# Second FFN of an adaLN block: gate multiplied into the down weights, expert outputs added straight into x, shared experts in one PSUM group, and the last routing in twelve parts

### What does this kernel compute?

```python
h = _layernorm(x) * (1 + cb) + sb
x = x + gb * ffn(h)          # gb: one value per batch and feature, |gb| >= 0.25

def ffn(x):
    topk_idx, tw = _route(x)            # 4 of 16 experts per token, in 2 of 4 groups
    combine = (one_hot(topk_idx) * tw[..., None]).sum(1)
    h = einsum('td,edf->etf', x, gate_w)     # F = 128
    u = einsum('td,edf->etf', x, up_w)
    y = einsum('etf,efd->etd', silu(h) * u, down_w)
    routed = einsum('etd,te->td', y, combine)
    sh = silu(x @ sh_gate_w) * (x @ sh_up_w) @ sh_down_w   # 2 shared experts' width
    return routed + sh
```

### Which lines change?

- **Gate in the down weights.** For batch 1, VectorE multiplies `wd` by 64 and by the gate in five pieces (four experts each, the last two) into a scratch buffer (`dx`), ScalarE copies each piece to f16 as high half, and VectorE subtracts for the low half. The pieces stand in slots 41 to 46, and the one instruction of 2304 on ScalarE and the two of 1152 on VectorE are gone.
- **Adds into x.** `add_expert` adds to x itself; the gate product and the addition at a chunk's end (L1467, L1472 on `ysb`) are gone from the second FFN, and the store waits for the last add.
- **First FFN's gate** becomes the scale of ScalarE's copy, from a column `gcol` that six 128x1 instructions on VectorE build at step 11; at a chunk's end VectorE has one instruction in place of two.
- **Shared experts in one group.** Expert 16's down product is not formed in its own step; in expert 17's step 24 matmuls add both up in one bank, and VectorE adds once. A chunk has ADDS = 17 adds. HELD is 4 in place of 3.
- **Routing in twelve parts.** Each of the six parts is cut in two. For all but the last routing both halves stand where the part stood. The last routing of batch 1 has one part after steps t = 6, 10, 14, ... 50.

```diff
-HELD = 3
+HELD = 4
...
-DOWN_HIGH_AT = CHUNKS_BEFORE[BLK] + 3
+DOWN_AT = CHUNKS_BEFORE[BLK] + 1
+ADDS = E + 1
+LATE_STEPS = 5 + ROUTE_PARTS
+SPREAD_PARTS = {6 + 4 * n: n for n in range(FINE * ROUTE_PARTS)}
...
+        def adds_before(d):
+
+            n = d - (NB - 1) * STEPS
+            return ADDS * (n // EX) + min(n % EX, E)
...
-            return bank[6 if smooth(s) else s % 2]
+            return bank[6 if smooth(s) else adds_before(s) % 2]
...
-                if n == DOWN_HIGH_AT and b + 1 == NB:
-
+                if 0 <= n - DOWN_AT < DOWN_PIECES and b + 1 == NB:
+
+                    q = n - DOWN_AT
+                    lot, held = down_piece(q)
                     act.wait_ge(probs_turned, NCH * b + CHUNKS_BEFORE[BLK - 1])
-                    act.wait_ge(wd_loaded, 32)
-                    act.mul(wd_high, wd[:, :, :], W_UP).then_inc(wd_high_ready, 1)
+                    act.wait_ge(wd_scaled, q + 1)
+                    act.copy(wd_high[:, lot, :], held).then_inc(wd_high_ready, 1)
...
-                    act.copy(ysb[:, :], bank[6][:, :]).then_inc(y_copied, 1)
+                    act.activation(ysb[:, :], bank[6][:, :], ACT.Copy, scale=gcol[:, 0:1]).then_inc(y_copied, 1)
...
-                    if n >= 2:
-
-                        pe.wait_ge(expert_added, n - 1)
-                    for k in range(PER):
-                        last = pair(down_bank(d)[:, k * P:(k + 1) * P],
-                                    [gp[:, n % HELD, h, k * P:(k + 1) * P] for h in range(2)],
-                                    [half_of[:, d % EX, :] for half_of in (wd_high, wd_low)])
-                    last.then_inc(down_made, 1)
+                    if d % EX != E:
+                        if adds_before(d) >= 2:
+
+                            pe.wait_ge(expert_added, adds_before(d) - 1)
+                        both = (d - 1, d) if d % EX > E else (d,)
+                        for k in range(PER):
+                            for at in both:
+                                last = pair(down_bank(d)[:, k * P:(k + 1) * P],
+                                            [gp[:, (at - (NB - 1) * STEPS) % HELD, h, k * P:(k + 1) * P] for h in range(2)],
+                                            [half_of[:, at % EX, :] for half_of in (wd_high, wd_low)],
+                                            start=at == both[0], stop=at == d)
+                        last.then_inc(down_made, len(both))
...
+                        gate = gbc[:, b, 1:2, :].broadcast_to([P, lot.stop - lot.start, P])
+                        dve.scalar_tensor_tensor(out=held, in0=wd[:, lot, :], scalar=W_UP, in1=gate,
+                                                 op0=ALU.mult, op1=ALU.mult).then_inc(wd_scaled, 1)
+                    if 0 <= q - 1 < DOWN_PIECES:
+                        lot, held = down_piece(q - 1)
+                        dve.wait_ge(wd_high_ready, q)
+                        dve.tensor_tensor(wd_low[:, lot, :], held, wd_high[:, lot, :], ALU.subtract)\
+                           .then_inc(wd_ready, 1)
...
-            def output(f, src):
-
-                dve.tensor_tensor(scaled[:, :, :], src[:, :].rearrange("p (k d) -> p k d", d=P),
-                                  gbc[:, f // CH, 1:2, :].broadcast_to([P, PER, P]), ALU.mult)\
-                   .then_inc(out_scaled, 1)
-                dve.wait_ge(out_scaled, f + 1)
+            def output(f):
+
+                dve.wait_ge(y_turned, f + 1)
                 o = x[:, f * PER:(f + 1) * PER, :]
-                dve.tensor_tensor(o, o, scaled[:, :, :], ALU.add).then_inc(out_ready, 1)
+                dve.tensor_tensor(o, o, bank[6][:, :].rearrange("p (k d) -> p k d", d=P), ALU.add).then_inc(out_ready, 1)
...
-                    own = scaled[:, k, :]
-                    weight = comb[:, c * PER + k, e:e + 1] if e < E else 1 / (G_UP * W_UP)
+                    own = x[:, f * PER + k, :]
+                    weight = comb[:, f % CH * PER + k, e:e + 1] if e < E else 1 / (G_UP * W_UP)
+                    last = dve.scalar_tensor_tensor(out=own, in0=y, scalar=weight, in1=own, op0=ALU.mult, op1=ALU.add)
```

More of the change, by code:

```diff
@@ L104 @@
 ROUTE_PARTS = 6
+FINE = 2
 POOL_FROM = CHUNKS_BEFORE[14]
@@ L300, in run @@
                 step(s)
-                if b < NB and t < LATE_STEPS:
+                if b < NB and t < (LATE_STEPS if b + 1 < NB else LATE_END):
                     late(b, t)
@@ L1348, in attention @@
                 if n in ROUTE_AT:
-                    routing(b, EARLY, ROUTE_AT[n])
+                    for k in range(FINE):
+                        routing(b, EARLY, FINE * ROUTE_AT[n] + k)
                 if n in COMB_AT and b == 0:
                     copy_weights(COMB_AT[n], bank[2])
-                if n in (DOWN_LOW_AT, DOWN_LOW_AT + 1) and b + 1 == NB:
-                    lot = slice(0, PIECE) if n == DOWN_LOW_AT else slice(PIECE, EX)
-                    dve.wait_ge(wd_high_ready, 1)
-                    dve.scalar_tensor_tensor(out=wd_low[:, lot, :], in0=wd[:, lot, :], scalar=W_UP,
-                                             in1=wd_high[:, lot, :], op0=ALU.mult, op1=ALU.subtract)\
-                       .then_inc(wd_ready, 1)
+                if b + 1 == NB:
+                    q = n - DOWN_AT
+                    if 0 <= q < DOWN_PIECES:
+                        lot, held = down_piece(q)
+                        if q == 0:
+                            dve.wait_ge(wd_loaded, 32)
+                            dve.wait_ge(measure_ready, pooled(b, NCH - 1))
+                        if q >= 2:
+                            dve.wait_ge(wd_ready, q - 1)
+                        gate = gbc[:, b, 1:2, :].broadcast_to([P, lot.stop - lot.start, P])
[6 more added lines that the diff above has]
+                           .then_inc(wd_ready, 1)
             def late(b, t):
@@ L1362, in late @@
                     split_input(b, CH - 1)
-                if 4 <= t < LATE_STEPS - 1 and t % PART_EVERY == 0:
-                    routing(b, LAST, (t - 4) // PART_EVERY)
+                if 4 <= t < LATE_STEPS - 1 and b + 1 < NB:
+                    for n in range(FINE):
+                        routing(b, LAST, FINE * (t - 4) + n)
+                if t in SPREAD_PARTS and b + 1 == NB:
+                    routing(b, LAST, SPREAD_PARTS[t])
                 if t == LATE_STEPS - 1 and b == 0:
```

82 lines of the change are left out of this document (47 added, 35 removed).

### What does the profiler show before the change?

One profiled execution on the slowest core, in us unless ns is written; L12 is line 12 of the kernel. 1 busy time (PEld: TensorE's weight loads), 2 busy tenths in 40 slices (PEclk: granted clock), 3 DMA queues, 4 the chain that ended last, 5 costly groups with the idle time before them and its releaser, 6 DMA issues.

```text
span 662.5 us, 10953 instructions
## 1 busy us (share of the span) xinstructions
PE 568.8 (86%) x3524; PEld 342.4 (52%) x3524; DVE 512.1 (77%) x1448; ACT 362.5 (55%) x722; POOL 362.1 (55%) x325
## 2 busy tenths in 40 slices
PE   2846878887877899898989999799988599999995
PEld 1734445565653454354545555465554365656563
DVE  3588899997776688656776675756976999898887
ACT  0623567687642633356775868655455355555552
POOL 4459455844104452869977677733314355555553
PEclk9997679898987799899998999999999999999999
DMA  6501000000004121131112220122100000000000
GB/s 187 159 2 35 1 0 1 1 0 1 1 13 115 69 72 45 63 96 49 63 48 60 69 65 32 51 63 63 49 1 16 2 1 17 2 17 2 17 1 17
DMA packets 21840, 26.01 MB, mean 39 GB/s; under 512 B 2628, under 2 KB 11864, under 8 KB 21784
## 3 DMA queue, kind: packets, MB, share of 16 engines
q1 hardware_dynamic: 21784, 25.33, 13.1%
HBM read 23.09 MB, written 2.23 MB: 38 GB/s over the span
## 4 chain that ended last, share of the span: by engine, by line
PE 42%; DVE 34%; issue 8%; ACT 7%; POOL 6%; SPq 1%; DMA 1%; DVEq 0%; ACTq 0%; POOLq 0%
PE bank L805 7%; PE bank L1053 7%; PE bank L806 7%; PE bank L807 6%; DVE row L1322 4%; PE bank L954 4%; DVE stage L1536 4%; ACT stage L745 4%; DVE pen L1328 3%; DVE row L1333 3%; DVE ysb L1515 2%; PE bank L939 2%; POOL sw L580 2%; PE bank L844 2%; PE bank L914 2%
## 5 line engine op out<-in xcount | busy, mean ns | idle before, releaser
L594 POOL TENSOR_TENSOR gp<-stage,gp 128x512 f16<-128x512 f32 x72 | 83.6, 1161 | 73.6 <-ACT gp L762 73.6
L580 POOL TENSOR_TENSOR sw<-hid,gp 128x512 f32<-128x512 f32 x64 | 81.4, 1271 | 76.9 <-DVE hid L1462 70.4
L1462 DVE SCALAR_TENSOR_TENSOR hid<-stage,bank 128x512 f32<-128x512 f32 x72 | 49.2, 684 | 63.5 <-ACT stage L745 62.1
L745 ACT ACTIVATE stage<-bank 128x512 f32<-128x512 f32 x144 | 84.7, 588 | 22.9 <-PE bank L807 22.6
L762 ACT CAST gp<-stage 128x512 f16<-128x512 f32 x72 | 44.4, 617 | 72.8 <-DVE stage L1536 72.8
L538 POOL TENSOR_TENSOR row<-row,dx 128x512 f32<-128x512 f32 (+3 forms) x48 | 54.6, 1141 | 54.3 <-ACT dx L642 54.0
L699 ACT COPY ptr<-bank 128x512 f32<-128x512 f32 (+2 forms) x80 | 41.5, 518 | 78.2 <-PE bank L939 77.6
L1053 PE MATMUL bank<-stage,wd 128*128 128x512 f32 x144 | 76.7, 615 | 7.2 <-DVE ysb L1467 7.2
L954 PE MATMUL bank<-v,ptr 128*128 128x128 f32 x544 | 77.0, 283 | 3.3 <-DVE x L1308 3.3
L954 PEld LDWEIGHTS bank<-v,ptr 128*128 128x128 f32 x544 | 70.9, 200 | 5.3 <-issue 3.9
L1515 DVE SCALAR_TENSOR_TENSOR ysb<-bank,comb,ysb 128x128 f32<-128x128 f32 x240 | 67.1, 342 | 0.1
(11 more groups left out here) (256 smaller groups left out, 1315.9 us busy)
## 6 DMA issues: line engine op xcount, KB each, us to landing
gp<-shares SPq DMA_DIRECT2D x64, 256.0 KB, 3.1
out_x<-x SPq DMA_DIRECT2D x8, 256.0 KB, 2.3
stage<-in_L_ffn_gate_w SPq DMA_DIRECT2D x1, 576.0 KB, 7.5
stage<-in_L_ffn_up_w SPq DMA_DIRECT2D x1, 576.0 KB, 4.2
stage<-in_L_ffn_gate_w SPq DMA_DIRECT2D x1, 448.0 KB, 6.9
stage<-in_L_ffn_up_w SPq DMA_DIRECT2D x1, 448.0 KB, 3.6
row<-in_L_wmod SPq DMA_DIRECT2D x1, 384.0 KB
stage<-in_L_ffn_sh_gate_w SPq DMA_DIRECT2D x1, 128.0 KB, 5.6
```

Of the source, the lines that this page charges most:

```text
L580: pool.tensor_tensor(sw[:, s % 2, :], hid[:, s % 2, :], wb[:, n % HELD_WEIGHTS, :], ALU.mult)\
L594: pool.tensor_tensor(gp[:, n % HELD, 1, :], act_g[:, s % 2, :], gp[:, n % HELD, 0, :], ALU.subtract)\
L745: act.activation(sg[:, s % 2, :], gate_bank(s)[:, :], func, scale=half_of / (H_UP * W_UP))\
```

### What were the times without the change?

| | |
|---|---|
| median of 3 runs | 667.53 us (665.21 to 668.34) |
| profiled execution | 664.28 us; its span, first to last instruction, 662.5 us |
| TensorE busy | 568.8 us (86% of the span) |
| VectorE busy | 512.1 us (77%) |
| ScalarE busy | 362.5 us (55%) |
| GpSimd busy | 362.1 us (55%) |
| second FFN | from about 497 us to the end |

### What was predicted before the run?

In a plain step of the second FFN TensorE bounds at 1.965 us, so only VectorE's delays to it can pay; -3.5 - 3.9 - 1.2 - 0.6 + 3.4 = -5.8 us, from 667.53 to 661.7 us, range 657 to 667.

### Did it help?

Change in run time: -1.1%.

The changed kernel takes 659.23 us (median of 4 runs, 658.89 to 661.05), the kernel before in the same session 667.0 us (4 runs, 665.21 to 668.34). The ratio is 0.9891 with a 95% interval of 0.986 to 0.9921, so 1.1% faster, 5 to 9 us. The forecast was 661.7 us, its range 657 to 667.

The account below looks back on a forecast made before the run.

Parts of the forecast that it names:

- last routing, twelve parts: Second FFN: batch 1's last routing costs 9.83 us before and 6.3 us in twelve spread parts, gain 3.5 us.
- chunk ends: Second FFN: three chunk boundaries lose their 1.30 us for gate product and addition, gain 3.9 us.
- tail: End of kernel: the pair's 24 matmuls, then four adds, and the store goes out at 658.6, gain 1.2 us.
- output of the first FFN, logits: First FFN's last end: VectorE, relieved of an addition, delivers the low half before the logits earlier, gain 0.6 us.
- gate in the down weights: End of batch 1's attention: the five pieces' scaling, copies and low halves delay TensorE, loss 3.4 us (bounds 0.6 and 6.0).
- the rule of 0.80 us of slack: Second FFN: VectorE absorbs 0.80 us behind a step's adds (0.33 idle, 0.47 spare); a part stalls its length less that.
- The hold of new parts' first instruction: Last routing: GpSimd's subtraction holds the first instruction of five new parts, adding some 0.75 us each.
- not held: Rival: GpSimd does not hold the new parts, routing costs 3.9 instead of 6.3 us, total 659.3 us; chance 0.16.
- slack absent: Rival: late adds use up the 0.47 us, routing loses 2.3 rather than gaining 3.5, total 667.5 us; chance 0.13.
- ScalarE's and VectorE's waits for each other: End of batch 1's attention: piece 1's copy delays activation and `hid`, TensorE's next up product at 490.7, +1.6 us more.
- the clock only as a rival: Rival: ten short TensorE idle times in the second FFN lower its clock, 20 us, total 681.7 us; chance 0.07.
- The hold of the third scaling: End of batch 1's attention: GpSimd's last `sw` delays piece 2's scaling by 0.8 us, and TensorE gets 0.6 more.

Follow-up runs that it names:

- together: Changed kernel with batch 1's last routing put back as two parts in each of steps t = 4 to 9: 664.39 us, ratio 0.9971 to the kernel before.
- shared_apart: Changed kernel with the two shared experts' outputs in PSUM groups of their own, each with its four adds, as in the kernel before: 659.42 us.
- no_gate: Changed kernel without batch 1's gate in the second FFN, down weights prepared as in the kernel before (part of the computation left out): 658.06 us.
- before_adds: Changed kernel with each of the twelve routing parts issued after its step's product and ahead of the adds, instead of behind them: 657.68 us.
- start_later: Changed kernel with all of batch 1's gated down-weight pieces one attention slot later, scalings and casts in slots 42 to 46: 659.01 us.
- casts_later: Changed kernel with each down-weight piece's cast one slot after its scaling and its subtraction one slot after the cast: 658.44 us.
- mended: start_later with one_by_one's routing: 654.42 us, ratio 0.9821 to the kernel before.
- both_later: mended, with each cast a slot after its scaling and each subtraction a slot after its cast: 651.99 us, ratio 0.9803 to the kernel before.
- six_parts: Changed kernel with batch 1's last routing in six parts eight steps apart instead of twelve parts four steps apart: 661.09 us.
- one_by_one: Changed kernel with the last routing's forty instructions one to a step, between product and adds: 653.30 us, ratio 0.9803 to the kernel before.
- one_scaling: no_gate plus one VectorE scaling of four experts' down weights in slot 41, whose result nothing reads: 659.84 us.
- routed_behind: both_later, with batch 1's early routing issued behind the next slot's row finish instead of ahead of it: 651.04 us, ratio 0.978 to the kernel before.

### Why was the prediction right?

| step of the forecast | forecast | measured | by |
|---|---|---|---|
| last routing, twelve parts | -3.5 | -4.26 | together |
| chunk ends | -3.9 | -3.87 | together, shared_apart |
| tail | -1.2 | -1.32 | the two traces |
| output of the first FFN, logits | -0.6 | 0.00 | no_gate |
| gate in the down weights | +3.4 | +3.10 | no_gate |
| sum | -5.8 | -6.35 | |

*Last routing.* The cost before (9.83) was right to 0.04 us, the rule of 0.80 us of slack to 0.02 at seven of the eight stalling parts, and its halves 0.33 and 0.47 are confirmed by before_adds. The hold of new parts' first instruction was right (0.98 against 0.18); at t = 38 it falls on the second. The parts' length was nearly right (16.1, measured 15.95). Ten parts were to stall and eight do: the forecast's 6.3 was 0.7 too high chiefly because I had not seen that the part at t = 34 lies on a chunk end (0.20) and the one at t = 38 behind the shorter adds (0.24). The rivals *not held* and *slack absent* fall. The 3.9 us of the former doesn't follow from its own terms either: 12.27 - 1.1 - 10 x 0.80 is 3.2.

*Chunk ends* went in full. *Tail*: the size is right, and its steps came as forecast (the last matmuls start 2.65 us behind the last product, the store 5.10 behind it). But shared_apart is shorter still, so it is the output's two instructions that count, and the shared group is no part of the gain.

*Logits.* The gain of 0.6 us isn't there: from `hid` of slot 41 TensorE needs 28.70 us to the logits before and 28.69 in no_gate. The step that failed is that VectorE, relieved of an instruction, would deliver the low half sooner. It starts it 0.5 us sooner (27.59 us behind that `hid` before, 27.07 in no_gate), but now behind the start of a subtraction of GpSimd's, which begins at 506.40, and takes as much longer. The kernel before, then no_gate:

```profile
504.63 1.05 DVE L1295 SCALAR_TENSOR_TENSOR h<-hT,h 128x512 f16<-128x512 f32 x1
506.55 1.56 DVE L1320 SCALAR_TENSOR_TENSOR h<-hT,h 128x512 f16<-128x512 f32 x1
```

That GpSimd holds it is read from the two traces; no run moves that subtraction.

The column `gcol` costs nothing as forecast: from the first FFN's first down product to slot 41 there are 267.9 to 271.0 us in the changed kernels and 270.3 before, so an effect of it is below what these executions differ by.

*Gate in the down weights.* Here the size was right and the mechanism mostly wrong. The step that failed is the one that brings TensorE's next up product from 489.1 to 490.7, +1.6, by ScalarE's and VectorE's waits for each other. What cost 1.7 us there was the clock behind the longer idle time; the waits were real but hidden, as start_later and casts_later show. VectorE's chain even came on time: counted from slot 41 as before, the second `hid` after it started at 489.2 and its product ended at 490.5 (forecast 489.3 and 490.6). TensorE's up product came at 490.8 (forecast 490.7), but without an idle time ahead of it, out of matmuls that had run slow. That two different causes give the same time is luck. I had brought up the clock only as a rival for the ten idle times in the second FFN, where it fell in none (the page's digit for the granted clock is 9 in every slice from 510 us to the end), and had not asked what the 0.6 us that I had just added to a 2.93 us idle time would do, with the earlier trace rows beside it. The hold of the third scaling was there too (1.38 us, as below), but its 0.6 us on TensorE weren't: from that product of V to the next are 3.48 us, before 3.49. The rest of the loss, 0.76 us, is the last row's statistics behind the pieces on VectorE, which the prediction had named as replacing the sum of its waits: TensorE idles 1.10 us for the normalised row instead of 0.45 before.

### What carries over to other kernels?

Work that an engine does beside the bounding one costs its length less the slack of the place, so small pieces in every step cost nothing where the same work in twelve lumps cost 5.6 us and packed into six neighbouring steps 9.9; measure the slack once at each possible place in the step, and prefer a place where the engine that holds such instructions (here GpSimd) is idle. Ahead of a long idle time of TensorE, ask of every instruction added before its releaser whether the clock survives: 0.69 us cost 2.3. Two costs that hide each other look harmless one by one, so take both away before calling either of them nothing; and compare stretches between the same instructions of two traces, since whole times mixed in up to 2.7 us of code that wasn't changed.

### What did the runs show of the hardware?

- TensorE's granted clock behind the idle time at slot 41 stayed at 1.00 (2.4 GHz) in the five kernels where it lasted 2.92 or 2.93 us (before, no_gate, start_later, mended, both_later) and fell to the 1.2 GHz level in all eight where it lasted 3.52 or 3.53 (changed, together, six_parts, before_adds, one_by_one, shared_apart, casts_later, one_scaling). It isn't the idle time's length alone: behind 2.76 us in the first FFN it had fallen (0.50 in 348:350 of the kernel before).
- In four of fourteen executions TensorE's last group ran at 0.31 us a matmul instead of 0.22, and the tail took 8.7 to 9.0 us instead of 7.8 (before_adds, no_gate, mended, routed_behind). It comes behind an idle time of 1.60 us, which the twelve kernels with the shared group have there, because its matmuls wait for GpSimd's low half of the last expert; in four of the twelve the granted clock fell from 1.00 to 0.50 right after it. The two with separate groups (before, shared_apart) idle at most 0.80 us there and kept 1.00. So the shared group may cost about 1 us in some executions; one trace of each kernel can't tell how often. TensorE, kernel before_adds:

```profile
650.07 0.22 PE L828 MATMUL bank<-row,gp 128*128 128x128 f16 x1 [1.61 <-POOL gp L613]
650.53 0.31 PE L830 MATMUL bank<-row,gp 128*128 128x128 f16 x1
```

- Idle times of 0.3 to 1.0 us every fourth step never lowered the clock (1.00 in each 4 us of 506:654 in the changed kernel). The Trainium skill, "TensorE: Matmul & The Clock Gate", section "A second HAM failure mode: psum-queue depth-cycling", lets small idle times between groups of matmuls move the clock up and down; no run here shows that for idle times this short and far apart.
- GpSimd held a VectorE instruction with one tensor from SBUF and 64 elements (0.98 us against 0.18), and the third scaling of 512 elements, in slot 43 (1.38 against 0.68 for the fourth) in the changed kernel:

```profile
491.92 1.38 DVE L1391 SCALAR_TENSOR_TENSOR dx<-wd,gbc 128x512 f32<-128x512 f32 x1
495.75 0.68 DVE L1391 SCALAR_TENSOR_TENSOR dx<-wd,gbc 128x512 f32<-128x512 f32 x1
```

  By the Trainium skill, "SBUF — State Buffer", section "SBUF: two separate sides", GpSimd and a VectorE instruction with two SBUF inputs, or in a mode that uses both ports, exclude each other for a whole instruction. The scaling, with two inputs from SBUF, agrees. The instruction with one tensor (0.98 us) agrees if it runs in such a mode, which the trace doesn't show. VectorE's adds and products, with one input from PSUM, ran beside GpSimd unheld in every step.
